# Layer-1 feed-forward chunks: the tokens of the next but one chunk are normalised at unit 7 instead of unit 9

### What is the reference?

```python
def _layernorm(x, axis=-1, eps=1e-05):
    m = jnp.mean(x, axis=axis, keepdims=True)
    v = jnp.var(x, axis=axis, keepdims=True)
    return (x - m) / jnp.sqrt(v + eps)

def _L1_ffn_ref(hidden_states, gate_weight, expert_up, expert_down, shared_up, shared_down):
    ...
    x = hidden_states.reshape(-1, H)
    combine = _route(x.astype(jnp.float32), gate_weight)
    up = jnp.einsum('th,ehi->eti', x, expert_up)
    down = jnp.einsum('eti,eih->eth', jax.nn.silu(up), expert_down)
    moe_out = jnp.einsum('te,eth->th', combine, down)
    shared = jax.nn.silu(x @ shared_up) @ shared_down
    return (moe_out + shared).reshape(B, S, H)
...
x = x + 0.5 * _L1_ffn_ref(_layernorm(x, axis=-1), ...)
x = x + _L1_attn_ref(_layernorm(x, axis=-1), ...)
x = x + 0.5 * _L1_ffn_ref(_layernorm(x, axis=-1), ...)
```

### Which lines change?

The place of the step "norm" in the table for reading ahead in layer 1 goes from 9 to 7. On DVE, which takes the routing steps of a place ahead of the reading steps, the order gate product 7, `pair`, gate product 8, `comb`, `parts`, gate product 9, normalisation becomes gate product 7, `pair`, normalisation, gate product 8, `comb`, `parts`, gate product 9. The other engines' orders stay as they are.

```diff
         GATES1 = dict(lt=4, sg=4, rank=5, order=6, pair=7, comb=8, parts=8, ct=11, ce=11)
-        READ1 = dict(stats=4, rs=4, norm=9, tr=11, xh=11, xl=11, router=13, lg=13)
+        READ1 = dict(stats=4, rs=4, norm=7, tr=11, xh=11, xl=11, router=13, lg=13)
```

### What did one profiled run look like?

One profiled execution on the slowest core, in us unless ns is written; L12 is line 12 of the kernel. 1 busy time (PEld: TensorE's weight loads), 2 busy tenths in 40 slices (PEclk: granted clock), 3 DMA queues, 4 the chain that ended last, 5 costly groups with the idle time before them and its releaser, 6 DMA issues.

```text
span 884.5 us, 11581 instructions
## 1 busy us (share of the span) xinstructions
PE 761.7 (86%) x3400; PEld 465.0 (53%) x3435; DVE 581.5 (66%) x1482; ACT 539.8 (61%) x939; POOL 527.4 (60%) x461
## 2 busy tenths in 40 slices
PE   3899998544999999989779599899989988788897
PEld 2677776433777776666553244444425433226665
DVE  5647458899745647666779688648846874617763
ACT  2888886502888887666464355575563546664665
POOL 4789897312788868766730055446654546565656
PEclk9899999865999999999985599999999998899999
DMA  9100020000000000000051230042041012000000
GB/s 229 32 1 0 1 119 1 0 0 0 1 1 0 1 0 1 1 0 1 0 114 30 60 85 1 2 98 46 1 107 39 1 36 85 1 1 1 13 13 24
DMA packets 18426, 25.35 MB, mean 29 GB/s; under 512 B 5660, under 2 KB 14280, under 8 KB 18120
## 3 DMA queue, kind: packets, MB, share of 16 engines
q1 hardware_dynamic: 17208, 24.60, 10.9%
q10 hardware_dynamic: 1136, 0.14, 0.1%
q0 software_dynamic: 32, 0.00, 0.0%
HBM read 8.35 MB, written 3.67 MB: 14 GB/s over the span
## 4 chain that ended last, share of the span: by engine, by line
PE 52%; DVE 29%; ACT 6%; issue 6%; POOL 4%; DMA 2%; SPq 1%; DVEq 0%; ACTq 0%; POOLq 0%; another core or an unknown queue 0%
PE ps L1048 6%; PE ps L744 5%; PE ps L1060 5%; PE ps L745 5%; PE ps L746 5%; PE ps L1033 4%; DVE work L1849 4%; PE ps L833 4%; PE ps L836 4%; PE ps L834 4%; DVE mc L1855 3%; PE ps L1070 3%; DVE hb L1671 3%; DVE xn L1507 2%; DVE v_sb L1762 2%
## 5 line engine op out<-in xcount | busy, mean ns | idle before, releaser
L661 POOL TENSOR_TENSOR qst<-hb,qst 128x512 fp32r<-128x512 f32 x144 | 187.4, 1306 | 65.1 <-ACT qst L1216 62.6
L1378 ACT ACTIVATE hb<-ps 128x512 f32<-128x512 f32 x256 | 141.4, 597 | 97.6 <-PE ps L1048 88.0
L1216 ACT ACTIVATE qst<-hb 128x512 fp32r<-128x512 f32 x240 | 151.0, 629 | 62.2 <-DVE hb L1671 61.2
L1671 DVE TENSOR_TENSOR hb<-hb,ps 128x512 f32<-128x512 f32 x192 | 130.2, 685 | 74.5 <-ACT hb L1207 34.3
L727 POOL TENSOR_TENSOR acc<-hb 128x512 f32<-128x512 f32 x65 | 82.4, 1287 | 133.1 <-ACT hb L1378 133.1
L661 POOL TENSOR_TENSOR kst<-hb,qst 128x512 fp32r<-128x512 f32 x96 | 124.6, 1307 | 46.8 <-ACT qst L1216 46.5
L1855 DVE TENSOR_REDUCE mc<-ps 128x1 f32<-128x512 f32 x192 | 119.9, 678 | 27.5 <-PE ps L1033 27.4
L1207 ACT ACTIVATE hb<-ps,b1T 128x512 f32<-128x512 f32 x160 | 109.7, 687 | 23.3 <-PE ps L746 22.8
L1048 PE MATMUL ps<-qst,kst 98*128 98x512 f32 x256 | 108.8, 458 | 9.6 <-ACT hb L1378 4.4
L1048 PEld LDWEIGHTS ps<-qst,kst 98*128 98x128 f32 x256 | 47.9, 199 | 97.0 <-ACT hb L1378 62.5
L834 PE MATMUL ps<-qst,kst 128*128 128x512 f32 x240 | 94.4, 393 | 0.0
(11 more groups left out here) (296 smaller groups left out, 1466.7 us busy)
## 6 DMA issues: line engine op xcount, KB each, us to landing
qst<-qk SPq DMA_DIRECT2D x48, 128.0 KB, 2.5
kst<-qk SPq DMA_DIRECT2D x48, 128.0 KB, 2.5
ffn_split<-qst SPq DMA_DIRECT2D x1, 1920.0 KB, 6.0
qst<-ffn_split SPq DMA_DIRECT2D x1, 1920.0 KB, 7.2
x<-in_L_attn_x_dram SPq DMA_DIRECT2D x2, 512.0 KB, 6.4
hb<-in_L_ffn_w_dram SPq DMA_DIRECT2D x1, 1024.0 KB, 9.0
out_dram<-x SPq DMA_DIRECT2D x4, 256.0 KB, 2.3
ffn_split<-kst SPq DMA_DIRECT2D x1, 640.0 KB, 9.1
```

What stands on the lines that cost most here:

```text
L661: nc.gpsimd.tensor_tensor(hidden_lo[u % SLOTS], hslot(S, u, True), hidden_hi[u % SLOTS].bitcast(F32), ALU.subtract).then_inc(hid_lo, 1)
L1216: A(hidden_hi[u % SLOTS], hslot(S, u, True), ACT.Copy).then_inc(hid_hi, 1)
L1378: A(probs_of(G * UN + n)[:, j, :], ps[:, at % SC_BANKS, :], ACT.Exp, scale=HD ** -0.5).then_inc(A1.ex, 1)
L1671: V.tensor_tensor(hslot(S, u, True), hslot(S, u, False), ps[:, G_BANKS[f.gate(u) % 2], :], ALU.mult).then_inc(S.gated, 1)
```

### What were the times without the change?

| what | value |
|---|---|
| time, median of 3 runs | 883.88 us (883.57 to 886.4) |
| the profiled execution: time, span | 886.27 us, 884.5 us |
| PE busy | 761.7 us (86%) |
| DVE busy | 581.5 us (66%) |
| ACT busy | 539.8 us (61%) |
| POOL busy | 527.4 us (60%) |
| chain that ended last, by engine | PE 52%, DVE 29%, ACT 6%, issue 6%, POOL 4% |

### Faster or slower?

New time over old: 1.0038, so close to no change.

| kernel | runs | median | ratio to the kernel before |
|---|---|---|---|
| before | 20 | 884.30 us | |
| changed | 20 | 887.93 us (884.4 to 890.07) | 1.0038, 95% interval 1.0028 to 1.0047 |

The account below looks back on a forecast made before the run. In four loop chunks PE waits behind DVE, which has no slack; the 0.3 us gain should be lost on in-order ACT. Four times 0.6 is 2.5 us: 883.9 + 2.5 = 886.4 us, within 884.0 to 887.6.

Parts of the forecast that it names:

- The step from PE's wait to DVE: Layer-1 loop chunks: PE waits 1.49 us for normalised tokens; with DVE's normalisation earlier, their transposes start 0.3 us earlier.
- The step to ACT: Layer-1 loop chunks: product 9 1.2 us later delays ACT's in-order copies and the router products; each chunk about 0.6 us longer.
- The rival of the prediction: ACT's copies between product 9 and the tokens take up the delay; earlier transposes gain 4 x 0.3 us = 1.2 us: 882.7 us.
- four times 0.6 is 2.5 us: Sum over the four layer-1 loop chunks, each ending about 0.6 us later: 2.5 us added to 883.9 us.
- within 0.3%: Whole kernel: time changes by no more than 0.3% (2.65 us), chance 0.52; slower by over 0.3% had 0.44.

Follow-up runs that it names:

- second comparison: The changed kernel run once more against the kernel before, beside the other follow-up runs: ratio 1.0027 (1.0016 to 1.0037), +2.4 us.

### Why the kernel became slower, and where the prediction fell short

**The main cause.** Moving DVE's normalisation (1.2 us) in front of the gate products of units 8 and 9 makes the last gate product of the chunk, that of unit 9, come 1.04 us later (373.41 before; 373.45 in the changed kernel, whose chunk began 1.00 us earlier). ACT copies that product first and takes four more operations behind it in its fixed order, the last of them being the copy of the next but one chunk's tokens, which comes 1.02 us later. DVE makes the low part of the tokens from that copy, and PE's router products wait for the low part and start 0.58 us later; PE takes the next chunk behind them. Each of the four chunks that read ahead grew by 0.65 to 0.85 us, 2.8 us in all, and the kernel went from 884.3 to 887.9 us (ratio 1.0038, 1.0028 to 1.0047). Two runs tell this cause from its rival, the combine weights, which also came a microsecond later. With the normalisation behind the weights, so that these were on time and only product 9 was late, the kernel lost the same 3.4 us and the four chunks grew by 3.1 us. With the normalisation at its new place, the weights later still and product 9 early, the four chunks were 0.1 us shorter than in the kernel before. The time of that kernel (ratio 0.9992) holds besides a gain of about 0.9 us in the third chunk of each stage, where its other order of the weights acts alone.

**The step from PE's wait to DVE.** The prediction said that PE's wait of 1.5 us for the normalised tokens would end 0.3 us earlier. The transposes of these tokens started 0.60 us earlier, and that bought nothing, as forecast. PE now waits 1.19 us for the combine weights just in front of them, and behind them the waits for what ACT makes took the 0.60 us back and 0.58 us more.

**The step to ACT.** Forecast were 1.2 us of delay for product 9 and, behind it, router products 0.6 us late. Measured were 1.04 and 0.58 us. In the first chunk the mechanism held in its order and nearly in its size. One link was not foreseen: PE stops first at the gates' copy of ACT (0.77 us) and then for 0.27 us at the router products. Both hang on the same queue of ACT, so the start of the router products is set by the last. A second one was not either: the first router product took 0.49 us behind its wait instead of 0.39, and the second one started 0.69 us late. That is what the chunk grew by, within 0.03 us.

**The rival of the prediction**, that ACT's copies between would absorb the delay, did not happen: ACT took the operations without a pause, and 1.04 us of delay in became 1.02 us out.

**What failed is the size of the sum.** Forecast were 886.4 us within 884.0 to 887.6; measured were 887.9 us. The term "four times 0.6 is 2.5 us" was too small. The times that it was made from give 0.65 us for a chunk and 2.6 us for four when they are not rounded. The chunks grew by 0.66, 0.66, 0.85 and 0.65 us, 2.8 us together, and the runs by 3.4 us in the first comparison and 2.4 us in a second one. The 2.8 us of the chunks lie inside both intervals. The largest one, 0.85 us, is the first chunk behind the attention: there the copy of the tokens came 1.19 us later and not 1.02. The forecast also started from 883.9 us, the median of three runs, where twenty runs gave 884.3. The time of 887.9 us is 0.3 us above the upper bound of 887.6 us. The growth seen in the four chunks ends under that bound (884.3 + 2.8 = 887.1 us), and so does the second comparison (884.3 + 2.4 = 886.7 us); the 0.6 us by which the first comparison exceeds the chunks is placed by no trace. The chance of "within 0.3%", called the likelier one, was built on a sum 0.15 us under the border of 2.65 us, and the change came out on the slower side at first (ratio 1.0038) and within 0.3% the second time (1.0027). Which side it belongs on is within the noise of either comparison.

**What stays open.** With the change in the first layer-1 stage alone the two chunks grew by 1.3 us but the runs only by 0.1 us (-1.0 to +1.2); with it in the second stage alone the chunks grew by 1.9 and the runs by 1.7 us. Whether the first stage's loss is partly made up later was not settled. A last chunk of that stage shorter by 1.1 us was seen in all the four traces whose first stage had the longer chunks, but also, by 1.2 us, in one where that stage was unchanged, and not in the one with product 9 early (20.22 us against 20.38). Of the kernel before there is one trace, so how often it has the short chunk is unknown.

### What carries over to other kernels?

A wait of the busiest engine names what ended last, not what will end last once it is gone. Before moving a step forward, look at what it pushes back on its own engine, and which in-order queue takes those results: here the gate product pushed back fed ACT, and ACT carried nearly all of the delay (1.04 us in, 1.02 us out) to the next wait of PE. An edit that moves a step in every chunk should also be looked at in the chunks that lack the neighbouring step: with the combine weights behind the last gate product, the third chunk of each stage took 18.1 us instead of 18.6. For an effect under the scatter of single executions, compare the length of the changed stretch between two fixed instructions, and let several runs give the total.

### What did the runs show of the hardware?

A stretch in which PE ran slower made a chunk shorter. In the last chunk of the first layer-1 stage DVE normalises tokens in another form (line 1507, the per-token factor read as a scalar) while POOL works. DVE and POOL of the kernel before:

```profile
432.86 3.08 DVE L1507 TENSOR_SCALAR xn<-x,mv,rstd 128x128 f32<-128x128 f32 x4
```

```profile
433.09 1.30 POOL L661 TENSOR_TENSOR qst<-hb,qst 128x512 fp32r<-128x512 f32 x1 [0.72 <-ACT qst L1216]
434.58 1.28 POOL L661 TENSOR_TENSOR kst<-hb,qst 128x512 fp32r<-128x512 f32 x1 [0.19 <-ACT qst L1216]
```

and of the changed kernel:

```profile
433.17 2.09 DVE L1507 TENSOR_SCALAR xn<-x,mv,rstd 128x128 f32<-128x128 f32 x4
```

```profile
433.39 1.28 POOL L661 TENSOR_TENSOR qst<-hb,qst 128x512 fp32r<-128x512 f32 x1 [0.71 <-ACT qst L1216]
435.52 1.28 POOL L661 TENSOR_TENSOR kst<-hb,qst 128x512 fp32r<-128x512 f32 x1 [0.85 <-ACT qst L1216]
```

The same four operations take 3.08 us where two POOL operations start beside them and 2.09 us where one does, about 1 us per POOL operation over the 1.12 us that four operations of the same line took elsewhere in the kernel before; in the loop chunks the four of line 1500 take 1.12 us too. That POOL's second operation came too late to collide goes back to PE. From 433.80 to 437.20 the mean granted clock was 0.71 in the changed kernel and 1.00 in the kernel before. Cut finer, it was 0.50 in the changed kernel from 432.60 to 435.40, which is the level of 1.2 GHz, and 1.00, the level of 2.4 GHz, from 436.00 on. In the stretch at 0.50 an up product took 0.63 us instead of 0.40, ACT's copy and POOL's operation came later, and DVE was done sooner. Before the clock fell PE had waited 1.25 us for normalised tokens; so it had in the kernel before, where the clock stayed at 1.00 here and fell only after 439. What set the moment is open.

```profile
433.80:437.20 3.40, 3.40 (x13) 2.31 (x12) 2.75 (x5) 1.51 (x3) 2.15 (x2) 0.71 0.00 0
```

(View by stretches, changed kernel: the stretch, its length, busy us and instructions of PE, PEld, DVE, ACT, POOL, then the granted clock, DMA share and GB/s.)

The page "SBUF — State Buffer" of the Trainium skill, in its section on the two separate sides, describes a port pair that VectorE's two-port operations and GpSimd share as an exclusive lock, held for the whole instruction. The trace agrees in this: an operation of line 1507 took 0.34 us in the median and up to 1.35 us, the length of one POOL operation, whereas the form of line 1500 never took more than 0.35 us. No run here shows which ports either form uses. All seven traces go together in this: in the five where the clock fell to 0.50 in this stretch the four operations took 2.09 to 2.10 us and the chunk 19.16 to 19.27 us, and in the two where it stayed at 1.00 they took 3.08 us and the chunk 20.22 and 20.38 us. That the collision made the difference of 1.1 us is read from these traces, not tested by a run of its own.

A product behind a wait of PE took longer than the same product in a stream: in the chunks that read ahead the first router product took 0.49 to 0.50 us behind a wait of 0.26 or 0.27 us and 0.39 us without one, at a granted clock of 1.00.
